# One core: a long convolution followed by a low-rank adapted matrix product, with its first stage reordered on all engines

### What does this kernel compute?

```python
# u = x: 32 x 64 x 1024 (batch, head, length), all in float32
K = 2 * einsum('hn,hnl->hl', Ct, exp(dtA[:, :, None] * arange(L))).real    # 64 modes for each head
y = irfft(rfft(x, 2 * L) * rfft(K, 2 * L))[..., :L] + x * D[:, None]
x = x + y * (arange(L) < length[:, None])[:, None, :]
base = einsum('bti,oi->bto', x, W) + b                                    # 1024 x 1024 weight
x = x + base + 2 * einsum('btr,bro->bto', einsum('bti,bir->btr', x, A[slot]), Bm[slot])
```

### What does the change do?

The work is the same, in another order. The powers are made in the order 2, 0, 3, 4, 5, 1, 6, 7, with three turn buffers in place of two, and those of group 4 come ahead of the first scan. The eight turns of `direct` are split: four (group 0) stand among the chains of groups 2 to 5, four (group 1) behind the injection of group 7. ScalarE issues the stores of the K rows itself, from two row buffers; SyncE loads the windows and Toeplitz tiles. `last_local(7)` comes behind `outputs(6)`. The second half of W is loaded once all direct products are done. There are 22 warm-up products instead of 12, and 8 more behind the first inject. The diff, cut to its core:

```diff
-WARM = 12
+WARM = 22
+WARM_GAP = 8
...
-        PB = (0, 1, 2, 3, 0, 1, 4, 2)
+        PB = (1, 1, 0, 2, 3, 4, 1, 0)
...
+
+        GEN = (2, 0, 3, 4, 5, 1, 6, 7)
...
+        KS = (0, 2, 3, 4, 5, 1, 6, 7)
...
+        YS = [(g, r) for g in (0, 2, 3, 1, 4, 5, 6, 7) for r in range(4)]
...
-            load_x(0)
+            load_x(2)
...
-            load_x(1)
-            load_x(2)
             load_x(3)
+            load_x(0)
+            load_x(4)
+            load_x(5)
             sp.wait_ge(zeros_stored, 32)
-            k_direct(0)
             for i in range(4):
                 load_window(i)
-            k_direct(1)
+            load_x(6)
             load_window(4)
             load_window(5)
-            load_x(4)
+            load_toep(2)
+            load_toep(3)
             load_window(6)
             load_window(7)
-            toeplitz(2)
-            toeplitz(3)
-            for i in range(8, 12):
-                load_window(i)
-            load_x(5)
-            load_window(12)
-            load_window(13)
-            load_x(6)
-            load_window(14)
-            load_window(15)
             load_x(7)
 
             sp.wait_ge(coef_ready, 4)
             sp.wait_ge(lam_ready, 2)
             sp.wait_ge(lag_ready, 1)
+            for i in range(8, 12):
+                load_window(i)
+            load_x(1)
+            load_toep(4)
+            sp.wait_ge(pows_ready, gen_at[1] + 1)
             load_w(0)
-            sp.wait_ge(y_ready, HD // 2)
+            load_toep(5)
+            for i in range(12, HD):
+                load_window(i)
+            sp.wait_ge(y_ready, y_done(1))
             load_w(1)
-            for q in range(4, NG):
-                toeplitz(q)
+            load_toep(6)
+            load_toep(7)
...
-            make_k_direct(0)
-            make_k_direct(1)
-            make_v(2, 2)
+            make_v(2, 0)
             inject(2)
-            direct(0)
-            make_v(3, 2)
+            make_k_direct(0, 2)
+            for _ in range(WARM_GAP):
+                pe.matmul(psY[:, 1, 0:256], cst[:, C_EYE:C_EYE + P], cst[:, 0:256], start=True, stop=True)
+            make_v(3, 1)
             inject(3)
             make_k(2, 3)
             make_k(3, 3)
-            for r in range(1, 5):
-                direct(r)
-            make_v(4, 4)
+            direct(0, 0)
+            direct(0, 1)
+            make_v(4, 3)
             inject(4)
             make_k(4, 4)
-            direct(5)
-            make_v(5, 5)
+            direct(0, 2)
+            direct(0, 3)
+            make_v(5, 4)
             inject(5)
-            direct(6)
-            direct(7)
+            make_k(5, 5)
+            make_k_direct(1, 5)
             outputs(2)
-            make_k(5, 5)
             outputs(3)
...
             make_k(7, 7)
+            for r in range(YQ):
+                direct(1, r)
             outputs(4)
             outputs(5)
+            outputs(6)
             last_local(7)
-            outputs(6)
             last_states(7)
...
+                act.wait_ge(k_made, k_at[q] + 1)
+                u = k_at[q] % 2
+                if k_at[q] > 1:
+                    act.wait_ge(k_stored[u], k_kept(KS[k_at[q] - 2]))
...
+                act.wait_ge(krow_ready, k_at[q] * 3 + 3)
+                if q < ND_DIR:
+                    for k in range(4):
+                        act.dma_start(kdir[q * G + k:q * G + G:4, Q:Q + L].rearrange("s (d j) -> d s j", d=ND),
+                                      krow[u][32 * k:32 * k + ND]).then_inc(k_stored[u], 16)
+                else:
+                    if q - ND_DIR > 1:
+                        act.wait_ge(toep_ready[q % 2], (q - ND_DIR) // 2 * 16)
+                    act.dma_start(kpad[q % 2, :, Q:2 * Q].rearrange("(s k) j -> k s j", s=2),
+                                  krow[u][0:P:32]).then_inc(k_stored[u], 16)
...
-            k_rows(1)
             sines(2)
+            turns(0)
             turns(3)
             copy_v(2)
+            sines(0)
+            turns(4)
+            k_rows(0)
             sines(3)
             copy_u(2)
-            take_y(0, 0)
             copy_v(3)
+            sines(4)
             copy_u(3)
-            turns(4)
-            turns(5)
             k_rows(2)
             k_rows(3)
+            turns(5)
+            take_y(0, 0)
+            sines(5)
             take_y(0, 1)
-            sines(4)
-            take_y(0, 2)
-            sines(5)
-            take_y(0, 3)
-            take_y(1, 0)
             copy_v(4)
             copy_u(4)
+            turns(1)
             k_rows(4)
-            take_y(1, 1)
+            sines(1)
+            take_y(0, 2)
+            turns(6)
+            take_y(0, 3)
             copy_v(5)
             copy_u(5)
-            turns(6)
-            take_y(1, 2)
+            k_rows(5)
             turns(7)
-            take_y(1, 3)
+            take_y(2, 0)
+            take_y(2, 1)
+            take_y(2, 2)
+            k_rows(1)
             sines(6)
-            for r in range(YQ):
-                take_y(2, r)
-            k_rows(5)
+            take_y(2, 3)
+            take_y(3, 0)
+            take_y(3, 1)
+            take_y(3, 2)
+            take_y(3, 3)
             sines(7)
-            for r in range(YQ):
-                take_y(3, r)
             copy_v(6)
             copy_u(6)
             k_rows(6)
             copy_v(7)
             copy_u(7)
+            k_rows(7)
             act.wait_ge(bias_ready, 1)
-            split_w(0)
-            split_w(1)
-            for r in range(YQ):
-                take_y(4, r)
-            k_rows(7)
 
 
             act.wait_ge(pows_ready, NG)
             act.wait_ge(v_made, 2 * (NG - ND_DIR))
             for r in range(YQ):
-                split_w(2 + r)
+                take_y(1, r)
+                split_w(r)
+            for r in range(YQ):
+                take_y(4, r)
+            for r in range(YQ):
                 take_y(5, r)
-            split_w(6)
-            split_w(7)
             for r in range(YQ):
                 take_y(6, r)
+                split_w(4 + r)
...
-            magnitude(0)
+            rotation(2)
+            magnitude(2)
+            powers(2)
+            whole(0)
+            fraction(0)
...
-            powers(0)
+            dve.tensor_tensor(lam_own[:], s_own, eq, ALU.mult).then_inc(lam_ready, 1)
+            dve.tensor_tensor(lam_cross[:], s_cross, eq, ALU.mult).then_inc(lam_ready, 1)
...
             dve.tensor_tensor(coef_lag[:, 0:HD, :], lag_whole[:, 0], lag_whole[:, 1], ALU.subtract).then_inc(lag_ready, 1)
-            whole(1)
-            fraction(1)
-            dve.tensor_tensor(lam_own[:], s_own, eq, ALU.mult).then_inc(lam_ready, 1)
-            dve.tensor_tensor(lam_cross[:], s_cross, eq, ALU.mult).then_inc(lam_ready, 1)
-            magnitude(1)
-            powers(1)
-            for q in (2, 3):
-                whole(q)
-                fraction(q)
-                rotation(q)
-                magnitude(q)
-                powers(q)
+            magnitude(0)
+            powers(0)
+            whole(3)
+            fraction(3)
+            rotation(3)
+            magnitude(3)
+            powers(3)
             make_mask()
+            whole(4)
+            fraction(4)
+            rotation(4)
+            magnitude(4)
+            powers(4)
...
+            def beside_a(d, after):
+                if (d, after) == (2, 0):
+                    whole(5)
+                    fraction(5)
...
+                if (d, after) == (4, 0):
+                    whole(1)
+                    fraction(1)
+                if (d, after) == (5, 0):
+                    magnitude(1)
+                if (d, after) == (5, 1):
...
+            def beside_b(d, after):
                 if (d, after) == (1, 0):
-                    for g in range(4, NG):
+                    whole(6)
+                    fraction(6)
...
+                if (d, after) == (3, 1):
+                    rotation(7)
+                if (d, after) == (4, 0):
+                    magnitude(7)
+                if (d, after) == (4, 1):
+                    powers(7)
...
+            def beside_c(d, after):
+                if (d, after) == (2, 0):
+                    for g in range(4):
                         eye_w(g)
...
-            scan(0, beside_pair(4, 5))
-            scan(1, beside_pair(6, 7))
-            scan(2, beside_last)
+            scan(0, beside_a)
+            scan(1, beside_b)
+            scan(2, beside_c)
+            for g in range(4, NG):
+                eye_w(g)
```

More of the change, by code:

```diff
@@ L101, in conv_then_lora @@
         turn1 = sb("turn1", [P, G, Q], stack=early)
+        coef_lag = sb("coef_lag", [P, HD + 3, ND], stack=early)
         early.close()
@@ L114, in conv_then_lora @@
         lag_turn = sb("lag_turn", [P, 3, HD], stack=before)
+        turn2 = sb("turn2", [P, G, Q], stack=before)
         before.close()
@@ L138, in conv_then_lora @@
         pows = [None] * NPB
```

(192 more changed lines are left out.)

5 lines of the change are left out of this document (removed).

### What does the profiler show before the change?

One profiled execution on the slowest core, in us unless ns is written; L12 is line 12 of the kernel. 1 busy time (PEld: TensorE's weight loads), 2 busy tenths in 40 slices (PEclk: granted clock), 3 DMA queues, 4 the chain that ended last, 5 costly groups with the idle time before them and its releaser, 6 DMA issues.

```text
span 372.6 us, 5439 instructions
## 1 busy us (share of the span) xinstructions
PE 326.9 (88%) x1848; PEld 271.2 (73%) x1848; DVE 273.7 (73%) x443; ACT 132.0 (35%) x237; POOL 7.2 (2%) x19
## 2 busy tenths in 40 slices
PE   0812998699999895849999999999999999999996
PEld 0702997699988794747877787778777877787775
DVE  6996528992969999479996678667866786678630
ACT  6947466243855664151121220122022202220211
POOL 1300020000000000000000000000000000000000
PEclk9975899999999998996999999999999999999999
DMA  7507074896772025010433323323332233233111
GB/s 258 243 0 229 5 225 141 272 332 177 323 275 66 0 59 183 15 28 2 145 106 116 95 102 107 118 84 115 104 119 97 100 104 121 84 114 101 38 56 56
DMA packets 23451, 45.81 MB, mean 123 GB/s; under 512 B 2748, under 2 KB 13452, under 8 KB 22158
## 3 DMA queue, kind: packets, MB, share of 16 engines
q1 hardware_dynamic: 23290, 45.39, 36.1%
q10 hardware_dynamic: 148, 0.26, 0.2%
HBM read 37.15 MB, written 8.50 MB: 122 GB/s over the span
## 4 chain that ended last, share of the span: by engine, by line
PE 70%; DVE 19%; DMA 4%; ACT 4%; issue 2%; SPq 0%; DVEq 0%; ACTq 0%
PE psU L560 17%; PE psU L548 17%; PE psU L564 16%; PE psY L459 6%; PE psU L422 3%; PE psV L408 3%; PE psY L554 2%; ACT turn L584 2%; PE psU L568 2%; DVE st L868 2%; DVE sx L866 2%; DVE sa L863 2%; PE psY L488 2%; PE psY L493 2%; DVE sx L865 2%
## 5 line engine op out<-in xcount | busy, mean ns | idle before, releaser
L548 PE MATMUL psU<-w_hi,xs_hi 128*128 128x512 f32 x256 | 64.9, 406 | 5.2 <-ACT xs_hi L766 5.2
L748 ACT ACTIVATE res<-psU 128x512 f32<-128x512 f32 x32 | 19.1, 598 | 137.9 <-PE psU L568 137.9
L564 PE MATMUL psU<-w_lo,xs_hi 128*128 128x512 f32 x256 | 64.8, 395 | 0.0
L560 PE MATMUL psU<-w_hi,xs_lo 128*128 128x512 f32 x256 | 64.0, 402 | 0.0
L548 PEld LDWEIGHTS psU<-w_hi,xs_hi 128*128 128x128 f32 x256 | 49.8, 195 | 17.6 <-issue 5.5
L564 PEld LDWEIGHTS psU<-w_lo,xs_hi 128*128 128x128 f32 x256 | 48.2, 188 | 11.5
L560 PEld LDWEIGHTS psU<-w_hi,xs_lo 128*128 128x128 f32 x256 | 46.9, 188 | 13.3 <-issue 3.2
L459 PE MATMUL psY<-x,window 128*128 128x256 f32 (+7 forms) x256 | 37.7, 307 | 4.9 <-DMA window<-kdir 3.3
L459 PEld LDWEIGHTS psY<-x,window 128*128 128x128 f32 x256 | 36.6, 191 | 6.4 <-issue 3.8
L1073 DVE COPY h_sum<-psY 32x128 f32<-32x128 f32 x16 | 4.5, 279 | 42.5 <-PE psY L554 42.5
L636 ACT ACTIVATE x<-psY 128x512 f32<-128x512 f32 x28 | 16.7, 599 | 38.2 <-PE psY L493 22.4
(11 more groups left out here) (136 smaller groups left out, 382.9 us busy)
## 6 DMA issues: line engine op xcount, KB each, us to landing
x<-xT SPq DMA_DIRECT2D x8, 1024.0 KB, 8.3
window<-kdir SPq DMA_DIRECT2D x16, 512.0 KB, 5.7
xt<-xB SPq DMA_DIRECT2D x16, 512.0 KB, 3.4
out<-res SPq DMA_DIRECT2D x32, 256.0 KB, 2.0
w_raw<-wT SPq DMA_DIRECT2D x2, 2048.0 KB, 10.4
toep<-kpad SPq DMA_DIRECT2D x6, 512.0 KB, 4.0
a_raw<-loraA SPq DMA_DIRECT2D x32, 64.0 KB, 1.7
b_raw<-loraB SPq DMA_DIRECT2D x32, 64.0 KB, 2.1
```

Of the source, the lines that this page charges most:

```text
L548: pe.matmul(acc[:, cols], xs_hi[u][:, c, :], w_hi[:, c, cols], start=(c == 0), stop=False)
L560: pe.matmul(acc[:, cols], xs_lo[u][:, c, :], w_hi[:, c, cols], start=False, stop=False)
L564: pe.matmul(acc[:, cols], xs_hi[u][:, c, :], w_lo[:, c, cols], start=False, stop=False)
```

### How long did it take before?

| what | before |
|---|---|
| time, median of 3 runs | 377.46 us (374.83 to 377.63) |
| profiled execution: time; span | 374.43 us; 372.6 us |
| first product of the second stage in the chain that ended last (L548) | 167.87 us after the start |
| TensorE busy (PE), whole span; first 170 us | 326.9 us (88%); 127.36 us |
| VectorE busy (DVE), whole span; first 170 us | 273.7 us (73%); 130.35 us |
| ScalarE busy (ACT), whole span | 132.0 us (35%) |
| granted TensorE clock, 20 to 30 us; 30 to 40 us; 40 to 140 us | 0.66; 0.50; 0.99 to 1.00 |
| median time from issue to landing: half the weight (2048 KB); a window; a Toeplitz tile | 10.4 us; 5.7 us; 4.0 us |

### What was predicted before the run?

VectorE's scans hold the first stage, then TensorE binds: 42 + 104 = 146 us, plus 5 and 3, starts the second stage at 154 instead of 167.9 us. 14 us less, 1 off for ScalarE: 377.5 - 13 = 364 us, range 357 to 372.

### Did it help?

Change in run time: -4.8%.

| | before | after |
|---|---|---|
| time, median | 376.14 us (4 runs, 373.76 to 377.63) | 358.09 us (4 runs, 355.75 to 358.75) |
| ratio, 95% interval | | 0.9522 (0.9465 to 0.9579) |
| profiled execution: time; span | 374.43 us; 372.6 us | 357.62 us; 355.8 us |
| first product of the second stage | 167.87 us | 151.32 us |
| from there to the end of the span | 204.7 us | 204.5 us |

Of these, 16.55 us (167.87 - 151.32) is the earlier start of the second stage, which itself lasts as long as before.

The account below looks back on a forecast made before the run.

Parts of the forecast that it names:

- First step: First stage: VectorE's three idle holes before its scans, 20.9 us in all, close; the last scan ends near 132 us.
- Second step: First stage: TensorE then binds; 42 + 104 us, plus 5 of waits and 3 to the second stage, gives 154 us.
- Third step: ScalarE's row stores for groups 6 and 7 wait for Toeplitz loads queued behind windows and half the weight: 1 us lost.
- The way to slower: Second weight half lands 10.4 us later, ScalarE's stall holds TensorE; costing 18 us, about 382 us; slower had chance 0.06.
- The clock at the start: Experiments' main rival: TensorE's clock, held up by longer warm-up, carries much gain; short warm-up would give 362 to 364 us.

### Why was the prediction right, and what its sum missed?

The kernel was timed at 358.09 us against 376.14 before (ratio 0.9522, 0.9465 to 0.9579). I had forecast 364 us, 13 us less than the 377.5 on record then, and a range of 357 to 372: the time lies near its lower end, and the gain of 18.1 us is 5.1 us larger than forecast.

**Main cause.** VectorE's scans set the first stage before: VectorE stood idle 17.9 us in front of two scans, waiting for copied chunk inputs, and 3.0 us for a buffer. After, it waits 0.7 us there. For that, two parts of the new order are needed, and with either undone about half of the gain or less stayed. With the direct turns of group 1 put back in front of the chains of groups 6 and 7, VectorE waited 16.0 us in front of the last scan, TensorE waited 11.2 us for that scan, and the second stage started 11.0 us later (367.39 us; where x of group 1 came late as well, 376.93 us and nothing left of the gain). With the group order put back to 0 to 7, the first scan started at 52.45 us instead of 42.80, and the second stage 8.2 us later (366.74 us). The two losses add to 19.2 us, more than the 16.55 that the second stage had gained, so the parts share a gain. My reading, which no run with both undone has shown: an early scan helps only if TensorE's list is free to feed the next one, and only if TensorE has other work left to run beside the last one.

**First step: VectorE's idle time in front of the scans closes.** Right, and a little small. My sum put the end of the last scan at 132 us, 20.9 us earlier; it ended at 129.3, 24.0 earlier. The rest is mainly a wait for sines beside the first scan (1.2 us before, none after), group 1's powers, which have no rotation (about 1.2 us), standing beside the scans in place of group 4's, and half of W's preparation (0.8 us), which moved behind the last scan.

**Second step: TensorE then binds.** Right, and the term was too large. I gave TensorE 104 us of work and 5 us of waits from the first scan on, and 3 us from the last state product to the second stage. From 42.8 to 149.4 us it took 106.6 us, in which it was busy for 100.1 and idle for 6.4: 13.5 us of its work, not the 10 I had assumed, stood in front of the first scan. Then it took 2.0 us to the second stage at 151.3, where I had 154. That step holds 2.6 of the 5.1 us by which the gain was missed.

**Third step: 1 us for ScalarE, whose row stores for groups 6 and 7 wait for Toeplitz loads.** Wrong. The wait was there for one of the two, about 1.5 us in front of group 6's store, but TensorE stood waiting for group 7's powers until 97.25 us anyway. With the stores given back to SyncE the second stage started 0.5 us earlier, and the time, 357.34 us, was the same within its interval. This is 1 us of the miss.

**The way to slower** (the second half of W lands too late) didn't come about: VectorE waited 1.4 us for that half and then 12.0 us for TensorE's outputs, so there was room. That a load queued late can hold TensorE was seen elsewhere: with the direct turns of group 1 put back ahead, TensorE waited 6.4 us for that group's x, and loading it earlier, with W later, gave 8.6 us.

**The clock at the start isn't the main cause.** TensorE's granted clock was 0.50 to 0.66 between 20 and 40 us before and 1.00 after. With the short warm-up put back it was 0.66 and 0.84 there, the first scan came 1.9 us later, and the second stage 0.46 us later (359.03 us). With two turn buffers the first scan came 2.5 us later and the second stage 0.93 us later (359.27 us). A delay of the first scan by 2 us is mostly taken up by TensorE's list behind it; one of 10 us isn't.

The last 1.5 us of the miss is the distance between 18.1 us, the medians' difference, and the 16.55 us by which the second stage starts earlier in the two traces; it lies within the spread of the runs (373.4 to 378.1 us for the kernel before over all comparisons). Left open: how the effect of the group order divides between group 2 coming first and group 4's powers coming ahead of the scan; the run undid both at once. Moving `last_local(7)` behind `outputs(6)` was not undone by itself either; from the end of `outputs(6)` to the second stage it was 8.2 us before and 8.5 us after, so that stretch holds none of the gain.

### What carries over to other kernels?

Where two engines feed each other through in-order lists, read the waits at the hand-over (here VectorE's waits in front of the scans), not the busy shares: neither engine was full before, and both lost time waiting for work that stood late in another engine's list. Move work that depends on nothing current to where its engine must otherwise wait for a long serial chain, and put the feeding of that chain in front of it; here the four direct turns, 18.5 us of TensorE's time, cost 11 us more in front of the last scan's inputs than beside that scan. Buffers, warm-up and the choice of the issuing engine, which came with it, moved the second stage by less than 1 us each. When an engine waits in front of an instruction with several inputs, look up when each of them landed before naming one: the 6.4 us wait looked like one for windows and was one for x.

### What did the runs show of the hardware?

VectorE's product of two SBUF tensors of 128x1024 took 3.38 us where the same one takes 1.22, while a GpSimd sum of two SBUF tensors ran. Rows of the kernel after, from the timelines of VectorE and of GpSimd (whose times are rough in this profile):

```profile
32.37 1.22 DVE L840 TENSOR_TENSOR pows<-modes 128x1024 f32<-128x1024 f32 x1
...
37.04 1.22 DVE L855 TENSOR_TENSOR rot<-cst,coef 128x1024 f32<-128x1024 f32 x1
38.17 3.38 DVE L840 TENSOR_TENSOR pows<-modes 128x1024 f32<-128x1024 f32 x1
```

```profile
37.22 3.25 POOL L1179 TENSOR_TENSOR b_stk<-scratch 2x1024 fp32r<-2x1024 f32 x1 [24.17 <-PE psV L414]
```

VectorE's row ends at 41.55 us, 1.08 us behind GpSimd's end at 40.47, as if it had begun only then. The GpSimd row in turn is 0.89 us longer than before the change, about what it overlaps VectorE's earlier product (37.04 to 38.26 us). Before the change the GpSimd sum (49.50 us, 2.36 long) fell into VectorE's idle time in front of the first scan; filling that idle time made the two meet, 2.2 us of VectorE's work just ahead of the scan. The Trainium skill, "SBUF — State Buffer", section "Who interferes with whom", states that a VectorE instruction with two SBUF inputs contends with a GpSimd instruction that reads SBUF, and that the one issued first blocks the other; the two rows agree. What it cost in the end wasn't tried; the copy that the first scan needs ended at 41.11 us, so the scan, at 42.80, could have started 1.7 us earlier at most, and the two runs in which it started 1.9 and 2.5 us later (short warm-up, two turn buffers) lost 0.46 and 0.93 us at the second stage.

Here a wait cost TensorE more than its length. Around the 6.4 us wait for x of group 1 (89.3 to 95.7 us) the granted clock was 0.69 in the stretch from 90 to 100 us; from 96 to 98 us, with TensorE at work again, it was 0.50, the lower of its two levels (1.2 of 2.4 GHz), and from 102 to 104 us 1.00. The eight heads of direct products took 21.0 us instead of 18.5.

```profile
90.00:100.00 10.00, 4.33 (x16) 4.11 (x16) 9.81 (x13) 1.00 (x1) 0.00 (x0) 0.69 1.06 412
```

This is the run with the direct turns ahead and x late; in the one with x loaded earlier the same stretch stood at 1.00, but there the clock was 0.50 from 144 to 150 us, behind the 11.2 us wait for the last scan. The Trainium skill, "TensorE: Matmul & The Clock Gate", section "What's actually happening", says that the slow clock is the default and that activity releases it; the rows agree.
